# A two-layer block on eight cores: the rounded high piece of the hidden layer made by a VectorE copy instead of a second gelu

## The diff under test

ScalarE computes each gelu once, into `whole`, and signals a new semaphore `h_ready`. VectorE waits for it, copies `whole` into `h_hi` (which rounds), waits for its own copy through `h_hi_ready`, and subtracts as before. TensorE's waits for a free PSUM bank go by `h_ready`.

```diff
@@ class Pipe
                 self.h_summed = sem(f"{tag}_h_summed")
+                self.h_ready = sem(f"{tag}_h_ready")
                 self.h_hi_ready = sem(f"{tag}_h_hi_ready")
@@ cut_hidden, on ScalarE
                         act.wait_ge(pipe.h_lo_ready, M * s + m - 1)
                     summed = ps_h[m % 2][:, 0:width]
-                    nc.scalar.activation(whole[:, m % 2, 0:width], summed, func, bias=b1[:, m:m + 1])
-                    nc.scalar.activation(h_hi[:, m, 0:width], summed, func, bias=b1[:, m:m + 1]
-                                         ).then_inc(pipe.h_hi_ready, 1)
+                    nc.scalar.activation(whole[:, m % 2, 0:width], summed, func, bias=b1[:, m:m + 1]
+                                         ).then_inc(pipe.h_ready, 1)
                     between(m)
@@ low_hidden, on VectorE
                 for m in range(M):
+                    dve.wait_ge(pipe.h_ready, M * s + m + 1)
+                    nc.vector.tensor_copy(h_hi[:, m, 0:width], whole[:, m % 2, 0:width]).then_inc(pipe.h_hi_ready, 1)
                     dve.wait_ge(pipe.h_hi_ready, M * s + m + 1)
                     nc.vector.tensor_tensor(h_lo[:, m, 0:width], whole[:, m % 2, 0:width],
                                             h_hi[:, m, 0:width].bitcast(F32), ALU.subtract
@@ layer1, on TensorE
                     if m >= 2:
-                        pe.wait_ge(pipe.h_hi_ready, M * s + m - 1)
+                        pe.wait_ge(pipe.h_ready, M * s + m - 1)
@@ TensorE, before the third modulation
-            pe.wait_ge(b.h_hi_ready, M)
+            pe.wait_ge(b.h_ready, M)
@@ TensorE, first layer of network a
                 if m >= 2:
-                    pe.wait_ge(a.h_hi_ready, m - 1)
+                    pe.wait_ge(a.h_ready, m - 1)
```

## The program it belongs to

```python
norm = where(m, layernorm(x) * (1 + scale) + shift, 0)
fwd = gelu(norm @ ssm_w1 + ssm_b1, approximate=False) @ ssm_w2 + ssm_b2
bwd = gelu(norm @ bwd_w1 + bwd_b1, approximate=False) @ bwd_w2 + bwd_b2
x = x + gate_msa * where(m, fwd + bwd, 0)
ff_norm = layernorm(x) * (1 + scale_mlp) + shift_mlp
h = gelu(ff_norm @ ff_w1 + ff_b1, approximate=True)
out = x + gate_mlp * (h @ ff_w2 + ff_b2)
```

## Baseline

| what | before |
|---|---|
| time, median of 3 runs | 281.83 us (281.7 to 282.26) |
| the profiled execution | 281.42 us; span of its slowest core 279.6 us, of the others 277.3 to 279.2 us |
| TensorE matmul busy | 255.1 us (91%), 1113 instructions |
| VectorE busy | 133.0 us (48%), 229 instructions |
| ScalarE busy | 83.0 us (30%), 142 instructions |
| GpSimd busy | 63.0 us (23%), 62 instructions |
| L428, gelu into `whole`, x40 | 26.1 us, 652 ns each |
| L429, gelu into `h_hi`, x40 | 25.8 us, 644 ns each |
| L557, `h_lo`, x40 | 27.1 us, 676 ns each |
| chain that ended last | PE 81%, DVE 9%, issue 4%, DMA 3%, ACT 1% |

### Its profile

One profiled execution on the slowest core, in us unless ns is written; L12 is line 12 of the kernel. 1 busy time (PEld: TensorE's weight loads), 2 busy tenths in 40 slices (PEclk: granted clock), 3 DMA queues, 4 the chain that ended last, 5 costly groups with the idle time before them and its releaser, 6 DMA issues.

```text
span 279.6 us, 2903 instructions; the slowest of 8 cores (277.3 to 279.6 us)
## 1 busy us (share of the span) xinstructions
PE 255.1 (91%) x1113; PEld 196.6 (70%) x1113; DVE 133.0 (48%) x229; ACT 83.0 (30%) x142; POOL 63.0 (23%) x62
## 2 busy tenths in 40 slices
PE   7597697799999999999998899999996999999993
PEld 4236565564588888887787767788884888888893
DVE  2646725349792572168137411331699117225321
ACT  4034656030002024561106664135310103351000
POOL 2242747602010030007105675132020000000000
PEclk9999889599999999999999999999998999999999
DMA  6999997334860057200030340022000001200021
GB/s 148 304 325 349 223 246 249 114 122 150 273 180 0 0 186 243 108 0 4 0 150 1 157 145 0 2 89 71 0 0 2 0 0 53 100 1 1 38 77 45
DMA packets 12213, 29.03 MB, mean 104 GB/s; under 512 B 1080, under 2 KB 2376, under 8 KB 11170
## 3 DMA queue, kind: packets, MB, share of 16 engines
q1 hardware_dynamic: 11634, 27.61, 30.9%
q0 software_dynamic: 512, 1.12, 1.5%
q10 hardware_dynamic: 48, 0.07, 0.1%
HBM read 23.48 MB, written 5.83 MB: 105 GB/s over the span
## 4 chain that ended last, share of the span: by engine, by line
PE 81%; DVE 9%; issue 4%; DMA 3%; ACT 1%; SPq 0%; DVEq 0%; ACTq 0%
PE ps_h L869 10%; PE ps_o L877 10%; PE ps_o L879 9%; PE ps_o L878 9%; PE ps_h L871 9%; PE ps_h L870 9%; PE ps_x L817 3%; DMA early<-in_L_cond_ffada_w 3%; PE ps_x L832 3%; PE ps_h L832 2%; PE ps_h L938 2%; PE ps_o L952 2%; PE ps_x L843 2%; PE ps_o L953 2%; PE ps_o L954 2%
## 5 line engine op out<-in xcount | busy, mean ns | idle before, releaser
L557 DVE TENSOR_TENSOR h_lo<-whole,h_hi 128x512 fp32r<-128x512 f32 (+1 forms) x40 | 27.1, 676 | 70.6 <-ACT h_hi L429 70.5
L869 PE MATMUL ps_h<-y_hi,w_hi 128*128 128x512 f32 x128 | 52.1, 407 | 1.2 <-DVE y_lo L550 1.2
L877 PE MATMUL ps_o<-w_hi,h_hi 128*128 128x512 f32 (+1 forms) x128 | 51.3, 401 | 0.0
L870 PE MATMUL ps_h<-y_lo,w_hi 128*128 128x512 f32 x128 | 51.2, 400 | 0.0
L871 PE MATMUL ps_h<-y_hi,w_lo 128*128 128x512 f32 x128 | 51.0, 399 | 0.0
L428 ACT ACTIVATE whole<-ps_h,b_all 128x512 f32<-128x512 f32 (+1 forms) x40 | 26.1, 652 | 83.3 <-PE ps_h L871 70.7
L879 PE MATMUL ps_o<-w_hi,h_lo 128*128 128x512 f32 (+1 forms) x128 | 49.6, 387 | 0.0
L878 PE MATMUL ps_o<-w_lo,h_hi 128*128 128x512 f32 (+1 forms) x128 | 49.5, 387 | 0.0
L869 PEld LDWEIGHTS ps_h<-y_hi,w_hi 128*128 128x128 f32 x128 | 24.9, 195 | 7.0 <-issue 1.6
L871 PEld LDWEIGHTS ps_h<-y_hi,w_lo 128*128 128x128 f32 x128 | 24.9, 194 | 5.5
L870 PEld LDWEIGHTS ps_h<-y_lo,w_hi 128*128 128x128 f32 x128 | 25.0, 196 | 5.2
(11 more groups left out here) (125 smaller groups left out, 303.9 us busy)
## 6 DMA issues: line engine op xcount, KB each, us to landing
raw<-in_L_cond_ff_w SPq DMA_DIRECT2D x3, 1024.0 KB, 11.7
x_sb<-in_x SPq DMA_DIRECT2D x3, 1024.0 KB, 7.3
raw<-in_L_cond_ada_w SPq DMA_DIRECT2D x3, 1024.0 KB, 5.9
out<-x_sb SPq DMA_DIRECT2D x3, 1024.0 KB, 4.2
early<-in_L_cond_ffada_w SPq DMA_DIRECT2D x4, 512.0 KB, 10.8
raw<-in_L_cond_ssm_w SPq DMA_DIRECT2D x2, 1024.0 KB, 7.1
raw<-in_L_cond_bwd_w SPq DMA_DIRECT2D x2, 1024.0 KB, 6.6
x_sb<-in_x SPq DMA_DIRECT2D x2, 512.0 KB, 6.4
```

The costliest lines, as they stand in the source:

```text
L557: nc.vector.tensor_tensor(h_lo[:, m, 0:width], whole[:, m % 2, 0:width], h_hi[:, m, 0:width].bitcast(F32), ALU.subtract).then_inc(pipe.h_l ...
L869: nc.tensor.matmul(to, cut_hi, hi, start=(k == 0), stop=False)
L870: nc.tensor.matmul(to, cut_hi, lo, start=False, stop=False)
L877: nc.tensor.matmul(to, hi, w2_hi[:, m, part], start=(m == 0), stop=False)
```

## On the chip

The kernel now needs 0.55% more time.

| | before | after |
|---|---|---|
| median (17 runs each, side by side) | 281.93 us | 283.39 us |
| the same without the executions named below (12 and 14 left) | 281.8 us | 283.3 us |
| ratio to before, 95% interval | | 1.0055 (1.0044 to 1.0066): slower |
| span of the slowest core in the profile | 279.6 us | 281.5 us |
| VectorE busy | 133.0 us (48%) | 156.1 us (55%) |

The account below looks back on a forecast made before the run. TensorE was taken to bound the kernel where the change acts. Search waits -1.45 us, clock -0.85 us and last tile +0.9 us less 0.14 were summed to -1.5 us: 281.8 becomes 280.3 us, range 278.5 to 282.6.

Parts of the forecast that it names:

- Where TensorE bounds the kernel, and where it waits: TensorE bounds where the change acts; it stops for VectorE 2.2 and 3.6 us in the slot search, 2.8 us before the last tile.
- The price of the copy: VectorE's added copy was estimated at 0.45 us; over 40 tiles 18 us more work, nearly all in idle time.
- The last tile: Before the last tile two copies join VectorE's queue, which has no pause: +0.9 us, less 0.14.
- The tallies: Slot search, 2.2 us wait: 0.55 us shorter, as ScalarE cuts weights 0.59 us earlier and GpSimd's subtractions start earlier.
- The slot positions and the short waits: Slot search: the 3.6 us wait 0.55 us shorter, the two short ones (counts and slot numbers) 0.35 us together.
- The clock: A shorter 2.2 us search wait may spare slow cores the lower clock from 30 to 37 us: half of 1.7 us, -0.85 us.
- The adverse case: Copy meets GpSimd, 0.7 us or more; search gains nothing; last-tile stop (2.8 plus 1.4 us) costs clock: about 283.5 us.

Follow-up runs that it names:

- tile 0 as before: The changed kernel, but in tile 0 ScalarE computes the gelu twice as before and VectorE makes no copy; ratio to before 1.0026 (1.0005 to 1.0048).

## Looking back

### Why the prediction was wrong

The forecast was 280.3 us, 1.5 us faster. The kernel became about 1.5 us slower (283.39 beside 281.93 us).

**Main cause.** TensorE waits for VectorE 1.2 us longer: 0.8 us more in front of the last tile and 1.0 us more for the tallies of the slot search, less 0.6 us in three smaller waits; and more of its work falls at the lower clock. The longer wait for the last tile comes from the copies themselves, two of 0.46 us in a queue of VectorE without gaps. The longer wait for the tallies comes from ScalarE being faster: its weight cuts come earlier, GpSimd's third subtraction then follows the second without a gap, and a small VectorE comparison is held through it (0.22 us before, 1.28 us after, on all eight cores). With the extra copies of tile 2 taken out the kernel took 0.9988 of the time before; with the copies kept and ScalarE's cuts made as late as before it took 1.0010; with both it took 0.9984, against 1.0050 to 1.0055 for the full change.

**Where along the kernel the time went.** These are means over the eight cores of one profile of each kernel, from the start of the first matmul of the third modulation (L832 before, behind the search) and of the first transpose of the last tile (L843 before, behind its wait). Up to the modulation the changed kernel is 0.8 us late (60.3 for 59.5 us; 0.6 us in a second profile of it), from there to the last tile it loses 0.8 us more in both profiles, and behind the last tile another 0.3 us (0.9 us in the second). On the slowest core of the first two profiles the three parts are 0.0, 0.9 and 1.1 us: the search lost nothing there in the end, since its modulation began at 60.8 us in both kernels. Why the late tallies were made good on that core is not shown.

**Where TensorE bounds the kernel, and where it waits: right.** The three places named (tallies, slot positions, last tile) are the ones that moved most or were longest.

**The price of the copy: right.** It was estimated at 0.45 us from single-input operations of the same size; it took 0.43 us, and 0.46 us to the next start. The Trainium skill, "VectorE: DVE Perf Modes", section on the perf-mode tier table, has float32 copies in SBUF at twice the rate of a two-tensor operation (at 2048 elements); the trace agrees in direction, with a factor of 1.6 at 512 columns, 0.43 us against 0.69 us.

**The last tile: right.** Two copies in a queue without gaps, less 0.14 us for an earlier low piece: predicted +0.76 us of wait, measured 2.8 to 3.6 us.

**The tallies: the step that failed.** The forecast took 0.55 us off this wait because ScalarE's cuts, and so GpSimd's subtractions, would come 0.59 us earlier and set VectorE free earlier. The wait grew by 1.0 us, a miss of 1.55 us. Two things were missed. First, GpSimd's first subtraction started 0.80 us earlier (29.06 for 29.86 us) and ended only 0.35 us earlier (30.79 for 31.14 us), and 0.21 us of both is that the first gelu began earlier in that execution (27.78 for 27.99 us): it took 1.73 us instead of 1.28 us, because it was itself held by VectorE's `h_lo`, which ran from 28.96 to 29.65 us. (The forecast took the first end from a quarter of four subtractions, 31.27 us; it was 31.14 us, which changes nothing in the argument.) Second, and this cost the time, in the kernel before the third subtraction waited for its cut, and that left a gap from 32.36 to 32.51 us around which two VectorE comparisons passed. The forecast moved GpSimd's work as a block and never asked which gap VectorE had been using. With the cuts put back to their old time the comparison took 0.22 us and the wait 2.2 us; with only the copies of tile 2 taken out, and the cuts early, it took 1.28 us and the wait 3.2 us. The Trainium skill, "SBUF — State Buffer", section "Who interferes with whom", says that VectorE and GpSimd share one pair of ports as an exclusive lock, that single-input VectorE operations in a two-port mode, or ones with two SBUF inputs, meet GpSimd there, that the later one is blocked for the whole instruction, and that on this chip reductions never are. The trace agrees in what it can show: the comparison, which started 0.12 us behind the subtraction, ended 0.09 us behind its end; a subtraction of GpSimd was held by a VectorE operation with two SBUF inputs; and a reduction before the change took 0.16 us from 32.57 us, while GpSimd's subtraction ran from 32.51 to 33.79 us. In which mode the comparison ran, no row shows.

**The slot positions and the short waits: right in direction, one size off.** Predicted -0.55 us for the long one, measured 3.6 to 3.4 us. That fits the first reason above, as at that place too GpSimd's first subtraction was held (1.73 us instead of 1.29 us), so that starting it early gained little; no run tests it there. The two short ones gave 0.4 us, predicted 0.35 us.

**The clock: wrong in sign.** The forecast gave back 0.85 us, on the ground that a shorter wait for the tallies would keep the slow cores at the full clock. As that wait grew to 3.2 us, the opposite happened: a mean clock of 0.968 to 0.971, which no core of the kernel before showed in 336 records, was there in 49 of 164 of the changed kernel, and on the slowest core the time at 1.2 GHz behind the last tile's wait doubled, from 3.4 to 6.8 us. The doubling goes with the wait for the last tile. Where that wait was 3.6 us it was there on 10 of 16 cores in two profiles of the full change, on 2 of 8 with ScalarE's cuts late and on none of 8 with tile 0 as before; where the wait was 2.8 us it was there on none of 30 cores in four profiles. The low mean clock needed more than that wait: with the last tile's wait long and the tallies' short such cores were 4 of 160 (0 of 88 with the cuts late, 4 of 72 with tile 0 as before), and with the tallies' long and the last tile's short 0 of 72. It fits this that taking out one cause gave back more than its own share; it is not shown by itself.

**The sum.** Forecast and result lie 3.0 us apart, -1.5 against +1.5 us. The waits are 1.9 us of that (forecast -0.69, measured +1.2): 1.55 us at the tallies, 0.35 us at the slot positions, next to nothing at the others. The other 1.1 us stand against the clock term.

**The adverse case** that the prediction named came out at its time, 283.5 us, but only in part by its mechanism, so the number is partly luck. The longer stop and the clock were there; the stop was 3.6 and not 4.2 us, the search did not merely gain nothing but lost 0.4 us of waits, and the copy did not meet GpSimd in front of the last tile (0.43 us there, up to 1.58 us elsewhere).

What the clock cost can be read behind the last tile: from its first transpose to the end, the 12 cores with the doubled stretch took 66.6 to 67.2 us, the other cores of the same three kernels (the full change twice, and the one with the cuts late) 65.4 to 66.1 us, and the cores before 65.6 to 66.2 us, so a doubled stretch costs about 1 us. What stays open: how much of the loss up to the modulation is the clock and how much the waits, as they were not separated there, and why the stretch doubled on some cores and not on others with the same waits. The Trainium skill, "TensorE: Matmul & The Clock Gate", Part 1, has an activity monitor whose window runs freely and is not reset when a kernel starts, so that the moment at which the level changes depends on where in the window the work begins; no run here tests that.

### What to carry to other kernels

When work is moved off an engine, follow what that engine feeds next: here a ScalarE with less work fed GpSimd earlier, and GpSimd closed the gap in which VectorE's small single-input operations used to slip through. Look in the trace for short instructions on VectorE that take as long as a GpSimd instruction, and for short ones that don't and why. And an engine that is busy 48% of the span can have queues without a gap; a copy added there costs its whole 0.46 us, while 24 such copies in its idle stretches cost nothing that stood clear of the noise (1.0015 of the time before, 0.9996 to 1.0034).

### What was not expected of the hardware

- Held instructions go both ways and can follow one another: short VectorE operations took 1.1 to 1.3 us (128x4: 1.12 us; 128x128: 1.28 us, and 0.22 us when free), copies of 0.43 us up to 1.58 us, and GpSimd's subtraction of 1.28 us took 1.73 us behind `h_lo`.
- One more ScalarE instruction of 0.62 us in each of two chunks, whose output nobody reads, took the kernel from 1.0050 to 1.0010 of the time before, as it delayed the cuts.
- TensorE's waits for VectorE were the same on all eight cores to within 0.4 us, while the spans of those cores differed by up to 4 us (278.1 to 282.1 us). What differs among the cores is the clock and the wait for the first weights (`early`, 1.8 to 3.3 us).
